# A conditioned two-stage sequence block in fp32: a 512-column second product over four PSUM banks, and an earlier second embedding

## The diff under test

- For blocks 2 to 13 the second product multiplies g_hi by w2_hi and w2_lo, now side by side in w2s, in one matmul of 512 columns for each hidden chunk; the lo*hi term stays a matmul of 256 columns, issued after the wide ones of all four tiles. The result of a tile has two halves of 256 columns. Four PSUM banks hold it: two of ps_o for tiles 0 and 1, and ps_h[2], ps_h[3] for tiles 2 and 3, which are also the banks of the first product's chunks 2 and 3.
- ScalarE copies the second half of a tile to SBUF (low_part), and VectorE adds the two halves (join), one tile at a time, in place of gate_half. GpSimd then multiplies by the gate (times_gate) and adds the gated bias (add_gated_bias), each over the whole block.
- gated gets two buffers, and the residual of a block comes one step later (block i-3 in step i).
- At the start, loads are reordered, and bias row and embedding of the second stage's scale move ahead of block 0's first product; the second group of warming matmuls goes.

```diff
-        gated = sb("gated", [P, BW])
+        gated = [sb(f"gated{q}", [P, BW]) for q in range(2)]
+        side = [sb(f"side{j}", [P, D]) for j in range(2)]
...
+        w2s = [sb(f"w2_split{f}", [P, HC, 2, D], F32R) for f in range(2)]
+        w2_hi = [w2s[f][:, :, 0, :] for f in range(2)]
+        w2_lo = [w2s[f][:, :, 1, :] for f in range(2)]
...
+        wide_psum = (ps_o[:, 0:2, :], ps_o[:, 2:4, :],
+                     ps_h[:, 2, :].rearrange("p (m d) -> p m d", d=D), ps_h[:, 3, :].rearrange("p (m d) -> p m d", d=D))
...
# SyncE: order of the loads
-            for h in range(2):
-                load_weights(w1[0], ssm_bwd_w1, h, s_w1l[0])
+            load_ada(1, 0, 1, ffada_w, s_ada[1])
+            load_weights(w1[0], ssm_bwd_w1, 0, s_w1l[0])
...
-            load_ada(1, 0, 2, ffada_w, s_ada[1])
-            for h in range(2):
-                load_weights(w2[0], ssm_bwd_w2, h, s_w2l[0])
             load_x(1, 1)
+            load_ada(1, 1, 2, ffada_w, s_ada1)
+            load_weights(w1[0], ssm_bwd_w1, 1, s_w1l[0])
...
# GpSimd
+            def times_gate(b, q, f):
+
+                upd = gated[q][:].rearrange("p (t d) -> p t d", d=D)
+                pool.wait_ge(s_gated, NT * b + NT)
+                nc.gpsimd.tensor_tensor(upd, upd, gate[f].unsqueeze(1).broadcast_to([P, NT, D]),
+                                        ALU.mult).then_inc(s_mult, 1)
+
+            def add_gated_bias(b, q, f):
+                upd = gated[q][:].rearrange("p (t d) -> p t d", d=D)
+                pool.wait_ge(s_mult, b - (WIDE0 - 1))
+                nc.gpsimd.tensor_tensor(upd, upd, gateb[f][:].unsqueeze(1).broadcast_to([P, NT, D]),
+                                        ALU.add).then_inc(s_upd, 2)
...
+            def step(i, q, fprev, fnext, plain=False, tail=False, split=None):
+
+
+                if plain:
+                    add_bias(i - 2, q, fprev, 1)
+                else:
+                    times_gate(i - 2, q, fprev)
+                if not tail:
+                    reciprocal_std(i + 2, q)
+                    neg_mean_rstd(i + 2, q)
+                if not plain:
+                    add_gated_bias(i - 2, q, fprev)
                 if split:
                     for h in range(2):
                         split_lo(*split[:3], h, s_wsplit_hi, split[3] + h)
-                if not tail:
-                    reciprocal_std(i + 2, q)
-                    neg_mean_rstd(i + 2, q)
-                add_bias(i - 1, fprev[1], 0)
                 if not tail:
                     add_shift(i + 2, fnext)
...
# ScalarE
+            def low_part(b, t):
+
+                act.wait_ge(s_o, NT * b + (t + 1))
+                nc.scalar.activation(side[t % 2][:], wide_psum[t][:, 1, :], ACT.Copy).then_inc(s_side, 1)
...
+                if not last:
+                    for t in range(NT):
+                        if t >= 2:
+                            act.wait_ge(s_gated, NT * (i - 1) + (t - 1))
+                        low_part(i - 1, t)
...
# VectorE
+            def join(b, q, t):
+                if t == 0:
+                    dve.wait_ge(s_res, b - 1)
+                dve.wait_ge(s_side, NT * (b - WIDE0) + (t + 1))
+                nc.vector.tensor_tensor(gated[q][:, t * D:(t + 1) * D], wide_psum[t][:, 0, :],
+                                        side[t % 2][:], ALU.add).then_inc(s_gated, 1)
...
                 g_low(i, q, 0)
                 g_low(i, q, 1)
-                residual(i - 2, fprev[0])
+                residual(i - 3, 1 - q, fres)
                 g_low(i, q, 2)
                 g_low(i, q, 3)
-                if not last:
-                    n_low(i + 1, 1 - q)
-                gate_half(i - 1, fprev[1], 0)
+                n_low(i + 1, 1 - q)
                 if not tail:
                     scale_rows(i + 2, fnext)
-                gate_half(i - 1, fprev[1], 1)
+                for t in range(NT):
+                    join(i - 1, 1 - q, t)
...
# TensorE
+                if after_wide and c >= 2:
+                    pe.wait_ge(s_gated, NT * (i - 2) + (c + 1))
...
+            def wide_product(b, q, f):
+
+                pe.wait_ge(s_ghi, HC * b + HC)
+                pe.wait_ge(s_gated, NT * b)
+                for t in range(NT):
+                    if t >= 2:
+                        pe.wait_ge(s_glo, HC * (b + 1) + (t + 1))
+                    for c in range(HC):
+                        nc.tensor.matmul(wide_psum[t], g_hi[q][:, c, t * P:(t + 1) * P], w2s[f][:, c, :, :],
+                                         start=(c == 0), stop=False)
+                pe.wait_ge(s_glo, HC * b + HC)
+                for t in range(NT):
+                    for c in range(HC):
+                        ins = nc.tensor.matmul(wide_psum[t][:, 0, :], g_lo[q][:, c, t * P:(t + 1) * P],
+                                               w2_hi[f][:, c, :], start=False, stop=(c == HC - 1))
                     ins.then_inc(s_o, 1)
...
+            embed(embed_rows(1)[0], 1, 0, s_ada[1], biased=True)
             pe.wait_ge(s_id, 1)
-            keep_warm(WARM[1])
             transposes(0, early=True, first=True, tiles=range(HEAD))
+            bias_row(1, 1)
             transposes(0, early=True, first=True, tiles=range(HEAD, NT))
-            embed(embed_rows(1)[0], 1, 0, s_ada[1], biased=True)
+            embed(embed_rows(1)[1], 1, 1, s_ada1, biased=True).then_inc(s_emb, 1)
...
-            bias_row(1, 1)
-            embed(embed_rows(1)[1], 1, 1, s_ada[1], biased=True).then_inc(s_emb, 1)
             transposes(1, early=True)
```

More of the change, by code:

```diff
@@ L37 @@
 EPS = 1e-6
+WIDE0 = 2
 HEAD = 2
@@ L41 @@
 CONDB = 8
-WARM = (6, 3)
+WARM = 6
 ONES = 32
@@ L72, in build @@
         w2 = [sb(f"w2_{f}", [P, HC, D]) for f in range(2)]
-        w2_hi = [sb(f"w2_hi{f}", [P, HC, D], F32R) for f in range(2)]
-        w2_lo = [sb(f"w2_lo{f}", [P, HC, D], F32R) for f in range(2)]
+        w2s = [sb(f"w2_split{f}", [P, HC, 2, D], F32R) for f in range(2)]
+        w2_hi = [w2s[f][:, :, 0, :] for f in range(2)]
+        w2_lo = [w2s[f][:, :, 1, :] for f in range(2)]
         adaw = [sb(f"adaw{f}", [P, 3, KD, D]) for f in range(2)]
@@ L112, in build @@
         s_ada0 = sem("ada_shift_loaded")
+        s_ada1 = sem("ffada_scale_loaded")
         s_adag = [sem(f"ada_gate_loaded{f}") for f in range(2)]
@@ L149, in build @@
         s_whi = sem("first_halves_hi_ready")
-        s_whi2 = sem("second_half_of_w1_hi_ready")
         s_cent = sem("early_centred_scaled_pair_ready")
@@ L164, in build @@
         s_gated = sem("gated_ready")
+        s_side = sem("low_part_of_tile_copied")
+        s_mult = sem("update_times_gate_ready")
         s_upd = sem("update_ready")
@@ L222, in _ @@
             load_x(2, 0)
+            for h in range(2):
+                load_weights(w2[0], ssm_bwd_w2, h, s_w2l[0])
             sp.dma_start(adabg[:].rearrange("p f d -> p (f d)"), gate_rows_b.broadcast_to([P, 2 * D])).then_inc(s_adabg, 16)
@@ L263, in neg_mean_rstd, with add_bias @@
                 nc.gpsimd.tensor_tensor(nmr[q][:], negm[q][:], rstd[q][:], ALU.mult).then_inc(s_nmr, 1)
-            def add_bias(b, f, j):
-                half = gated[:, 2 * j * D:(2 * j + 2) * D].rearrange("p (t d) -> p t d", d=D)
-                pool.wait_ge(s_gated, 2 * b + (j + 1))
+            def add_bias(b, q, f, j):
+                half = gated[q][:, 2 * j * D:(2 * j + 2) * D].rearrange("p (t d) -> p t d", d=D)
+                pool.wait_ge(s_gated, NT * b + (2 * j + 2))
                 nc.gpsimd.tensor_tensor(half, half, gateb[f][:].unsqueeze(1).broadcast_to([P, 2, D]),
                                         ALU.add).then_inc(s_upd, 1)
+            def times_gate(b, q, f):
[8 more added lines that the diff above has]
+                                        ALU.add).then_inc(s_upd, 2)
             def add_shift(b, f):
@@ L302, in _ @@
             split_lo(w1_lo[0], w1[0], w1_hi[0], 0, s_whi, 1)
-            split_lo(w1_lo[0], w1[0], w1_hi[0], 1, s_whi2, 1)
-            split_lo(w2_lo[0], w2[0], w2_hi[0], 0, s_whi, 2)
+            split_lo(w1_lo[0], w1[0], w1_hi[0], 1, s_whi, 2)
             reciprocal_std(1, 1)
             add_shift_tail(1)
-            split_lo(w2_lo[0], w2[0], w2_hi[0], 1, s_whi, 3)
-            def step(i, q, fprev, fnext, tail=False, split=None):
-                add_bias(i - 2, fprev[0], 1)
+            split_lo(w2_lo[0], w2[0], w2_hi[0], 0, s_whi, 3)
+            split_lo(w2_lo[0], w2[0], w2_hi[0], 1, s_whi, 4)
+            def step(i, q, fprev, fnext, plain=False, tail=False, split=None):
[8 more added lines that the diff above has]
+                    add_gated_bias(i - 2, q, fprev)
                 if split:
@@ L341, in _ @@
             pool.wait_ge(s_gateb, 2)
-            add_bias(0, 0, 0)
+            add_bias(0, 0, 0, 0)
             add_shift(3, 0)
@@ L345, in _ @@
             neg_mean_rstd(4, 0)
-            add_bias(0, 0, 1)
-            add_bias(1, 0, 0)
+            add_bias(0, 0, 0, 1)
+            add_bias(1, 1, 0, 0)
```

(141 more changed lines are left out.)

## The program it belongs to

```python
emb = silu(t) @ ada_w + ada_b
shift, scale, gate_msa = split(emb, 3, axis=1)
norm = layernorm(x) * (1 + scale[:, None]) + shift[:, None]
norm = where(m, norm, 0)
fwd = gelu(norm @ ssm_w1 + ssm_b1) @ ssm_w2 + ssm_b2          # exact gelu
bwd = flip(ssm(flip(norm), bwd_w1, bwd_b1, bwd_w2, bwd_b2))
x = x + gate_msa[:, None] * where(m, fwd + bwd, 0)
shift_mlp, scale_mlp, gate_mlp = split(silu(t) @ ffada_w + ffada_b, 3, axis=1)
ff_norm = layernorm(x) * (1 + scale_mlp[:, None]) + shift_mlp[:, None]
h = gelu(ff_norm @ ff_w1 + ff_b1)                              # tanh gelu
return x + gate_mlp[:, None] * (h @ ff_w2 + ff_b2)
```

## Baseline

| what | before |
|---|---|
| median of 3 runs | 214.77 us (213.05 to 215.12) |
| the profiled execution's own time | 213.13 us |
| its span | 211.3 us |
| TensorE matmul busy | 205.9 us (97%) |
| VectorE busy | 176.1 us (83%) |
| ScalarE busy | 133.9 us (63%) |
| GpSimd busy | 124.4 us (59%) |
| granted TensorE clock | 0.998 |

### One profiled run, no edit

How to read it: one execution, slowest core, us unless ns; L and a number is a source line. 1 busy time by engine, 2 the same in 40 slices (tenths; PEclk the granted TensorE clock), 3 DMA queues, 4 the chain that set the end, 5 groups by cost and what they waited for, 6 DMA issues and landing times.

```text
span 211.3 us, 3690 instructions
## 1 busy us (share of the span) xinstructions
PE 205.9 (97%) x1321; PEld 184.7 (87%) x1321; DVE 176.1 (83%) x370; ACT 133.9 (63%) x233; POOL 124.4 (59%) x96
## 2 busy tenths in 40 slices
PE   7899999999999999999999999999999999999993
PEld 3578898998989899898989899898989989898993
DVE  7799999899799897899999897979889796462645
ACT  4369687929578494968779292956839294735400
POOL 3466385658391925949593946839294774617140
PEclk9999999999999999999999999999999999999999
DMA  6998830000000000000000000020202002020205
GB/s 203 343 405 286 275 121 0 5 0 0 0 3 0 3 0 0 0 0 0 3 0 0 0 5 0 0 102 2 99 0 99 0 16 83 0 99 0 99 3 199
DMA packets 5201, 12.96 MB, mean 61 GB/s; under 512 B 706, under 2 KB 1090, under 8 KB 5188
## 3 DMA queue, kind: packets, MB, share of 16 engines
q1 hardware_dynamic: 5042, 12.72, 16.4%
q10 hardware_dynamic: 146, 0.07, 0.2%
HBM read 8.60 MB, written 4.19 MB: 61 GB/s over the span
## 4 chain that ended last, share of the span: by engine, by line
PE 94%; DMA 2%; DVE 1%; SPq 1%; issue 0%; DVEq 0%
PE ps_o L792 43%; PE ps_h L774 42%; PE ps_n L757 7%; DMA adaw<-ada_w 2%; PE ps_o L737 2%; PE ps_n L792 1%; PE ps_h L737 1%; DVE norm L582 0%; SPq L209 0%; DVE norm L637 0%; DVE norm L633 0%; DVE gated L718 0%; PE ps_o L731 0%; DVE X L724 0%; SPq L199 0%
## 5 line engine op out<-in xcount | busy, mean ns | idle before, releaser
L269 POOL TENSOR_TENSOR gated<-gated,gateb 128x512 f32<-128x512 f32 x30 | 49.1, 1637 | 60.5 <-DVE gated L550 60.4
L439 ACT ACTIVATE ps_h<-ps_h,cond 128x512 f32<-128x512 f32 x64 | 42.3, 661 | 53.1 <-PE ps_h L774 50.3
L792 PE MATMUL ps_o<-w_hi,g_hi 128*128 128x256 f32 x252 | 72.4, 287 | 0.0
L792 PE MATMUL ps_o<-w_hi,g_lo 128*128 128x256 f32 x252 | 71.3, 283 | 0.0
L792 PE MATMUL ps_o<-w_lo,g_hi 128*128 128x256 f32 x252 | 71.3, 283 | 0.0
L774 PE MATMUL ps_h<-n_hi,w_hi 128*128 128x512 f32 x128 | 50.2, 392 | 0.0
L774 PE MATMUL ps_h<-n_hi,w_lo 128*128 128x512 f32 x128 | 50.0, 391 | 0.0
L792 PEld LDWEIGHTS ps_o<-w_lo,g_hi 128*128 128x128 f32 x252 | 48.4, 192 | 0.1
L792 PEld LDWEIGHTS ps_o<-w_hi,g_hi 128*128 128x128 f32 x252 | 48.3, 192 | 0.1
L792 PEld LDWEIGHTS ps_o<-w_hi,g_lo 128*128 128x128 f32 x252 | 48.3, 192 | 0.0
L543 DVE TENSOR_TENSOR g_lo<-ps_h,g_hi 128x512 fp32r<-128x512 f32 x64 | 42.2, 682 | 7.0 <-ACT g_hi L442 6.7
(11 more groups left out here) (72 smaller groups left out, 196.6 us busy)
## 6 DMA issues: line engine op xcount, KB each, us to landing
X<-x SPq DMA_DIRECT2D x7, 512.0 KB, 5.6
y<-X SPq DMA_DIRECT2D x7, 512.0 KB, 2.6
w<-ssm_bwd_w SPq DMA_DIRECT2D x4, 256.0 KB, 5.6
w<-ff_w SPq DMA_DIRECT2D x4, 256.0 KB, 6.3
adaw<-ada_w SPq DMA_DIRECT2D x3, 256.0 KB, 4.9
X<-x SPq DMA_DIRECT2D x2, 256.0 KB, 3.1
adaw<-ffada_w SPq DMA_DIRECT2D x1, 512.0 KB, 5.7
b2s<-b SPq DMA_DIRECT2D x1, 384.0 KB, 8.0
```

Of the source, the lines that this page charges most:

```text
L269: nc.gpsimd.tensor_tensor(half, half, gateb[f][:].unsqueeze(1).broadcast_to([P, 2, D]), ALU.add).then_inc(s_upd, 1)
L439: nc.scalar.activation(ps_h[:, c, :], ps_h[:, c, :], func, bias=b1s[:, f * HC + c:f * HC + c + 1]).then_inc(s_gelu, 1)
L792: ins = nc.tensor.matmul(dst, g[:, c, t * P:(t + 1) * P], w[:, c, :], start=(c == 0 and n == 0), stop=(c == HC - 1 and n == 2))
```

## Timing with the edit

Slower: a run takes 5.9% more time than it did.

The changed kernel takes 228.75 us (median of 4 runs, 224.75 to 229.74) against 214.24 us for the kernel before in the same comparison: a ratio of 1.0587, with a 95% interval of 1.0511 to 1.0663. The profiled execution took 227.88 us and has a span of 226.1 us, 14.8 us more than before.

What follows compares the result with a forecast made beforehand. TensorE was taken to bound the kernel. 214.8 + 14.8 (waits in steps 4 to 10) - 0.9 (other five steps) - 0.8 (embedding) was called about 227 us, less 1.6 by the profiled time: 226 us, range 211 to 229.

Steps and rivals of the forecast that it cites:

- TensorE gains 0.18 us per block: Second product: 16 matmuls of 512 and 16 of 256 columns take 5.57 us instead of 5.75; 2.2 us over 12 blocks.
- GpSimd's product with the gate (times_gate) holds the variance, then its addition falls between the residual's instructions, and the bank is free 10.1 us into the step: Stage one, steps 4 to 10: TensorE asks at 8.2 us, waits 1.9; net loss 1.75 per step, 12.2 us in all.
- The two steps with weight splits: Stage one: two of the seven waiting steps lose another 1.3 us each, 2.6 us together.
- The sum: Whole kernel: 214.8 + 14.8 - 0.9 - 0.8, given as about 227 us.
- the 1.6 us for the profiled time: Whole kernel: going by the profiled time makes the forecast sum 1.6 us less; 226 us was then said.
- The earlier embedding gives 0.8 us: Start: embedding moved ahead of block 0's product, its bias row off the chain; at most 0.86 us, counted as 0.8.
- Stage two has no wait, as its residual starts just ahead of GpSimd's addition: Stage two: the residual is one instruction starting just ahead of GpSimd's addition, so no wait was expected.
- the 3.0 us that were forecast without new waits: Whole kernel: 2.2 us from wide products and 0.8 from the embedding, giving about 211.5 us if no new waits arise.

## Review

### Why the prediction was right in direction and size, and where its parts were off

- **Main cause.** The kernel takes 228.75 us against 214.24, and the loss lies in the seven steps that hold a wide product, GpSimd's addition of the gated bias over a whole block and the masked residual (steps 4 to 10). They take 99.9 us instead of 84.7, 15.2 us more. Two things come together. First, GpSimd's addition of the gated bias over 128x1024 runs between the residual's instructions on VectorE, which then take 3.8 instead of 1.66 us. Second, the wide product needs, in the middle, banks that VectorE releases only behind that residual. With the addition held back until the residual had ended, and nothing else changed, the time was 212.87 us, where the changed kernel's runs took 224.75 to 229.74. With the residual moved behind the release of the banks it was 218.62 us: the collisions of steps 4 and 5 (2.2 and 2.8 us for the residual) then cost nothing, 11.9 us each, and later ones still did, most behind the two steps with weight splits. With a GpSimd addition of the same size put into the kernel before, whose second product needs no such bank, it was 213.07 us against 213.49 without it; there the residual collided in two steps more than before, and the steps kept their 12.1 us, so that run does not show what seven collisions in a row would cost that kernel.
- **"TensorE gains 0.18 us per block" (16 matmuls of 512 and 16 of 256 columns instead of 48 of 256).** Right: undisturbed steps went from 12.10 to 11.90 or 11.92 us.
- **"GpSimd's product with the gate (times_gate) holds the variance, then its addition falls between the residual's instructions, and the bank is free 10.1 us into the step."** Right in mechanism. The bank's g_low ended 9.6 us into step 4 (67.58 - 57.98), and TensorE waited 1.46 us there, and some 1.2 in the four other steps without splits, not 1.9. Net, these five steps lost 1.34 us each, where 1.75 was forecast: the wait was smaller, and the matmuls right behind it took 0.3 us more, for which there was no term.
- **The two steps with weight splits.** This was the term that was too small: 3.9 and 4.7 us were lost, where 1.75 + 1.3 = 3.05 was forecast. The residual took 4.8 and 5.8 us there, TensorE idled 2.2 and 3.0 us, and then the mean granted clock of the step was 0.89 to 0.90 instead of 1.00; TensorE's matmuls took 1.6 us more in each than in the steps without splits. The forecast had no term for the clock. That the seven steps came so near is luck: 14.8 us were forecast and 15.2 measured, as the wait that was forecast too long and the missing clock nearly cancel. In the one run with a mean granted clock of 0.998 instead of 0.984 the span was 222.6 us, 3.5 less than the profiled 226.1; no trace of it is kept, so that it is the same two steps that differ is not shown.
- **The sum.** 214.8 + 14.8 - 0.9 - 0.8 is 227.9, not about 227; with the 1.6 us for the profiled time taken off it gives the 226 that was forecast.
- **"The earlier embedding gives 0.8 us."** This failed: step 3 began 0.1 us later than before. TensorE started the first second product 0.9 us earlier, and then waited 0.8 us for the rows of block 2, because GpSimd's two splits of w2 (2.55 us) now ran where block 2's power for 1/std could have; before, they had ended 2.8 us ahead of it.
- **"Stage two has no wait, as its residual starts just ahead of GpSimd's addition."** Right in three of four steps: steps 11 to 13 took 11.91 us each, without a wait for a bank, and the residual began 1.2 us ahead of GpSimd's addition. Step 14 took 12.28 us: there the residual began 0.6 us behind the addition and took 2.8 instead of 1.21 us.
- **A second limit that was not there.** After the result I held that VectorE and GpSimd wait for each other in a loop of 13 us per step, beside the banks. With the residual moved behind the release of the banks step 4 took 11.92 us, so the loop is no limit there.
- **The change without the collision.** Its own gain is nearly gone too: with the addition held back until the residual had ended, the span is 210.8 us against 211.3 before, and the time the same within the noise (212.87 against 213.49 us). The steps of the first stage that hold or follow a weight split take 12.2 us and more instead of 11.9, and the start is 0.5 us later, which leaves 0.5 of the 3.0 us that were forecast without new waits (2.2 for the wide products and 0.8 for the start).

### What to carry to other kernels

Before an operation is moved to GpSimd, look at which VectorE instructions with SBUF operands will run beside it, and at who waits for the results of those instructions; the same 2.1 us cost nothing in the kernel before, in the two steps in which an added GpSimd operation caused it, and over 1 us per step in the changed one. When a product takes over banks of another stage, the engine that releases them enters TensorE's path with all that stands ahead of the release in its queue. One semaphore wait that moves an operation out of the way can be worth more than the work that the change saves.

### What the runs showed of the hardware

- A VectorE instruction that stands still for GpSimd shows as a long busy instruction, not as a wait. One scalar_tensor_tensor on 128x256 takes 0.47 us (median) and up to 2.62 us beside a GpSimd addition of 2.65 us, while g_low, with one operand in PSUM, took 0.67 to 0.69 us in all its 64 instances, also in those that ran beside a weight split of GpSimd. The Trainium skill ("SBUF — State Buffer", section "Who interferes with whom") says that a VectorE instruction with two SBUF inputs, or in a 2-port mode, and a GpSimd instruction that reads SBUF exclude each other for the whole instruction, and that one with at most one SBUF input does not contend. By that rule the trace agrees, in both parts and with the numbers just given.
- The chain of waits names VectorE's residual with 3.73 us as if this were its work; who held it had to be read from the timeline of both engines.
- In the profiled execution the granted clock fell below 1.00 behind idle times of TensorE of 2.2 and 3.0 us, to 0.69 in the 5.6 us behind the first of them, a mean over the levels of 1.2 and 2.4 GHz; behind 1.46 us it stayed at 1.00. One of the kernel's four runs had a mean granted clock of 0.998. The Trainium skill ("TensorE: Matmul & The Clock Gate", section "HAM oscillation — how this bites in real kernels") tells of products that begin at the lower level behind a wait; the trace agrees: eight matmuls of 512 columns took 3.26 us there, and 2.11 us behind a shorter wait.
